# Value and layer-1 key projections as three f32r products of split operands, on eight cores

### What is the reference?

```python
x = x + tanh(g_xattn[0]) * xattn0(layernorm(x), ctx)      # q = LN(x) Wq ; k, v = ctx Wkv ; 16 heads of 16 ; Wc
x = x + tanh(g_ffn[0])   * bitlinear_ffn(layernorm(x))    # weights to -1, 0, 1; activations to 8 bits; gelu
x = x + tanh(g_xattn[1]) * xattn1(layernorm(x), ctx, ctx) # Q, K, V with biases; 16 heads of 16 ; Wo
x = x + tanh(g_ffn[1])   * mole_ffn(layernorm(x))         # W1, relu, W2, each with routed rank-8 experts
```

### Which lines change?

The context (`ctxh`, `ctxl`) and the three weights `wv0`, `wk1`, `wv1` are split into an f32r high part (a copy that rounds) and an f32r low part (the rest), all by GpSimd: `ch`, `cl`, `wh`, `wl`. The parts of `wv0` and `wk1` lie in space of `KS[1]` that is written later. `v` of both layers and `k` of layer 1 add three f32r products, high x high, high x low and low x high, where they had one f32 product; `k` of layer 0 stays f32. The order of calls changes on TensorE, VectorE, ScalarE and GpSimd, and with it the bank table; `keep_clock` issues 37 matmuls instead of 21.

```diff
+        ctxh, ctxl = (sb(n, [P, KT, TK], F32R) for n in ("ctxh", "ctxl"))
+        wv1h, wv1l = (sb(n, [P, KT, D], F32R) for n in ("wv1h", "wv1l"))
+        def stacks(u):
+            return KS[1][:, u, :].rearrange("p (k d) -> p k d", k=KT)
+
+        split = [(wv[0], stacks(4), stacks(5)), (wk[1], stacks(6), stacks(7)), (wv[1], wv1h[:, :, :], wv1l[:, :, :])]
...
+            def ch():
+                for k in range(KT):
+                    pool.wait_ge(ld[f"ctx{k}"], DMA)
+                gp.tensor_scalar(ctxh[:, :, :], ctxT[:, :, :], 1.0, 0.0, ALU.mult, ALU.add).then_inc(done["ch"], 1)
+            def cl():
+                await_done(pool, "ch")
+                gp.tensor_tensor(ctxl[:, :, :], ctxT[:, :, :], raw(ctxh[:, :, :]), ALU.subtract).then_inc(done["cl"], 1)
+            def wh(i):
+                w, high, _ = split[i]
+                pool.wait_ge(ld[("wv0", "wk1", "wv1")[i]], DMA)
+                gp.tensor_scalar(high, w[:, :, :], 1.0, 0.0, ALU.mult, ALU.add).then_inc(done["wh"], 1)
+            def wl(i):
+                w, high, low = split[i]
+                await_done(pool, "wh", i)
+                gp.tensor_tensor(low, w[:, :, :], raw(high), ALU.subtract).then_inc(done["wl"], 1)
...
+            def terms(c, i):
+                _, high, low = split[i]
+                return ((ctxh[:, c, :], high[:, c, :]), (ctxh[:, c, :], low[:, c, :]), (ctxl[:, c, :], high[:, c, :]))
...
+                if L:
+                    await_done(pe, "cl")
+                    await_done(pe, "wl", 1)
+                    for n, (x, w) in enumerate(terms(c, 1)):
+                        last = mm(PS[:, bank("K", L, o), :], w[:, cols], x, start=(c == 0 and n == 0),
+                                  stop=(c == KT - 1 and n == 2))
...
             def v(L, b, t):
...
                 for c in range(KT):
-                    last = mm(PS[:, bank(*use), t * D:(t + 1) * D], ctxT[:, c, tile * P:(tile + 1) * P],
-                              wv[L][:, c, :], start=(c == 0), stop=(c == KT - 1))
+                    for n, (x, w) in enumerate(terms(c, 2 * L)):
+                        last = mm(PS[:, bank(*use), t * D:(t + 1) * D], x[:, tile * P:(tile + 1) * P], w,
+                                  start=(c == 0 and n == 0), stop=(c == KT - 1 and n == 2))
```

GpSimd's new list, and TensorE's at the turn of the layers (from the first layer-1 queries on):

```diff
             begin()
             rstd(0, 0)
+            ch()
             rstd(0, 1)
+            cl()
+            wh(0)
+            wl(0)
+            wq(1, 0, 0)
+            wh(1)
+            wh(2)
             wq(0, 0, 0)
-            wq(1, 0, 0)
+            wl(1)
+            wq(0, 1, 0)
+            wq(1, 0, 1)
+            wq(1, 1, 0)
             wq(0, 0, 1)
-            wq(1, 0, 1)
-            wq(0, 1, 0)
-            wq(1, 1, 0)
+            rstd(1, 0)
+            wq(0, 1, 1)
             bo()
-            wq(0, 1, 1)
-            rstd(1, 0)
+            wl(2)
             wq(1, 1, 1)
...
+            keep_clock(2, 'XT', 2, 0)
+            xt(2, 0)
             ksel_(1, 1)
...
+            q(1, 0, 0)
             q(1, 0, 1)
-            q(1, 0, 0)
...
+            keep_clock(2, 'QSa', 1, 0)
             qsel_(1, 0, 0)
             qsel_(1, 0, 1)
...
+            ksel_(1, 3)
+            keep_clock(1, 'PV', 1, 0, 0)
             s1(1, 0, 0)
             s1(1, 0, 1)
...
+            keep_clock(2, 'MT', 1, 0, 0)
+            dn(1, 1)
             mt(1, 0, 0)
...
+            keep_clock(2, 'PV', 1, 0, 0)
+            ksel_(1, 2)
             s2(1, 0, 0)
...
+            keep_clock(3, 'PV', 1, 0, 0)
             mt(1, 0, 1)
```

More of the change, by code:

```diff
@@ L38 @@
 BANKS = {
[L39 to L44, removed]
[12 rows of a table removed]
-    ('KSa', 1, 0): (3,), ('KSb', 1, 0): (1,), ('KSa', 1, 3): (7,), ('KSb', 1, 3): (2,), ('V1', 1): (5,), ('XQ', 1): (7,),
-    ('XT', 2, 0): (4,), ('UP', 1, 0): (1,), ('Q', 1, 0, 1): (4,), ('Q', 1, 0, 0): (7,), ('UP', 1, 1): (3,),
-    ('KSa', 1, 2): (0,), ('KSb', 1, 2): (2,), ('QSa', 1, 0): (1,), ('QSb', 1, 0): (7,), ('V1', 0): (4,),
[17 rows of a table removed]
+    ('XT', 0, 0): (4,), ('K', 0, 0): (3,), ('K', 0, 1): (4,), ('Q', 0, 0, 0): (2,), ('XT', 0, 1): (0,),
+    ('Q', 0, 0, 1): (6,), ('KSa', 0, 0): (3,), ('KSb', 0, 0): (7,), ('KSa', 0, 1): (4,), ('KSb', 0, 1): (1,),
+    ('QSa', 0, 0): (5,), ('QSb', 0, 0): (2,), ('KSa', 0, 2): (0,), ('KSb', 0, 2): (6,), ('KSa', 0, 3): (1,),
[17 rows of a table added]
+    ('KSb', 1, 1): (3,), ('Q', 1, 0, 0): (4,), ('Q', 1, 0, 1): (5,), ('QSa', 1, 0): (7,), ('QSb', 1, 0): (1,),
[18 rows of a table added]
 }
@@ L92 @@
         1, 5), (1, 1, 6), (1, 1, 7),),
[2 rows of a table removed]
[2 rows of a table added]
         "wsc": ((),),
-        "rc": ((0, 0, 1), (0, 0, 0), (0, 1, 0), (0, 1, 1), (1, 0, 0), (1, 0, 1), (1, 1, 0), (1, 1, 1),),
-        "nr": ((0, 0, 1), (0, 0, 0), (0, 1, 0), (0, 1, 1), (1, 0, 0), (1, 0, 1), (1, 1, 0), (1, 1, 1),),
+        "rc": ((0, 0, 0), (0, 0, 1), (0, 1, 0), (0, 1, 1), (1, 0, 0), (1, 0, 1), (1, 1, 0), (1, 1, 1),),
+        "nr": ((0, 0, 0), (0, 0, 1), (0, 1, 0), (0, 1, 1), (1, 0, 0), (1, 0, 1), (1, 1, 0), (1, 1, 1),),
         "res": ((0, 0), (0, 1), (1, 0), (1, 1),),
         "am": ((0,), (1,),),
[1 row of a table added]
         "qs": ((0,), (1,),),
         "xr": ((0,), (1,),),
[1 row of a table removed]
         "gs": ((0,), (1,),),
[1 row of a table removed]
[1 row of a table added]
         "hs": ((0,), (1,),),
         "hr0": ((0,), (1,),),
[1 row of a table added]
         "g2": ((0,), (1,),),
@@ L137 @@
         "rstd": ((0, 0), (0, 1), (1, 0), (1, 1), (2, 0), (2, 1), (3, 0), (3, 1),),
-        "wq": ((0, 0, 0), (1, 0, 0), (0, 0, 1), (1, 0, 1), (0, 1, 0), (1, 1, 0), (0, 1, 1), (1, 1, 1),),
-        "xb": ((1,), (0,),),
+        "ch": ((),),
+        "cl": ((),),
+        "wh": ((0,), (1,), (2,),),
+        "wl": ((0,), (1,), (2,),),
+        "wq": ((1, 0, 0), (0, 0, 0), (0, 1, 0), (1, 0, 1), (1, 1, 0), (0, 0, 1), (0, 1, 1), (1, 1, 1),),
+        "xb": ((0,), (1,),),
         "brr": ((),),
@@ L370, in _ @@
             rstd(2, 1)
-            xb(0)
+            brr()
             rstd(3, 0)
-            brr()
             rstd(3, 1)
@@ L520, in _ @@
             kh(0, 0)
+            kh(0, 1)
+            qh(0, 0, 0)
             qh(0, 0, 1)
-            qh(0, 0, 0)
-            kh(0, 1)
-            qa(0, 0)
+            xe(0, 1)
             ka(0, 0)
             ka(0, 1)
+            qa(0, 0)
+            ka(0, 3)
             ka(0, 2)
-            xe(0, 1)
             wa(0)
+            qh(0, 1, 0)
+            tgt()
+            qh(0, 1, 1)
+            ve0(0)
+            ex(0, 0, 0)
             ve0(1)
-            qh(0, 1, 0)
-            qh(0, 1, 1)
+            ex(0, 0, 1)
+            qa(0, 1)
+            ex(0, 0, 2)
             wa(1)
[L534 to L537, removed]
-            ex(0, 0, 1)
-            ve0(0)
-            ex(0, 0, 2)
-            wa(3)
             ex(0, 0, 3)
             ex(0, 0, 4)
-            tgt()
             ex(0, 0, 5)
             ue(0, 0, 0)
+            wa(2)
             ex(0, 0, 6)
+            wa(3)
             ex(0, 0, 7)
@@ L558, in _ @@
             ue(0, 1, 0)
-            kh(1, 0)
             ex(0, 1, 6)
             ex(0, 1, 7)
+            kh(1, 0)
+            ue(0, 1, 1)
             xv(0)
             ge(0, 0)
-            ue(0, 1, 1)
             ae(0, 1, 0)
+            ae(0, 1, 1)
             ge(0, 1)
-            ae(0, 1, 1)
+            ka(1, 0)
             hr1(0)
+            tv0(0)
             kh(1, 1)
-            tv0(0)
-            ka(1, 0)
-            ka(1, 3)
-            ka(1, 1)
-            xv(1)
-            xe(2, 0)
-            ge(1, 0)
-            qh(1, 0, 1)
-            qh(1, 0, 0)
-            ge(1, 1)
-            qa(1, 0)
+            xv(1)
+            ge(1, 0)
+            ge(1, 1)
+            xe(2, 0)
+            ka(1, 1)
+            qh(1, 0, 0)
+            qh(1, 0, 1)
+            qa(1, 0)
+            hr1(1)
+            ka(1, 3)
+            tv0(1)
             ka(1, 2)
-            tv0(1)
-            hr1(1)
             ex(1, 0, 0)
             ex(1, 0, 1)
-            ex(1, 0, 2)
             xe(2, 1)
@@ L589, in _ @@
             qh(1, 1, 1)
+            ex(1, 0, 2)
+            qa(1, 1)
             ex(1, 0, 3)
-            qa(1, 1)
             ex(1, 0, 4)
+            ue(1, 0, 0)
             ex(1, 0, 5)
-            ue(1, 0, 0)
             ex(1, 0, 6)
@@ L597, in _ @@
             ex(1, 1, 0)
+            ae(1, 0, 0)
             ue(1, 0, 1)
@@ L600, in _ @@
             ae(1, 0, 1)
-            ae(1, 0, 0)
             ex(1, 1, 2)
@@ L611, in _ @@
             ue(1, 1, 1)
-            ze(0, 0)
             ae(1, 1, 0)
             ae(1, 1, 1)
+            ze(0, 0)
             re(0, 0)
@@ L620, in _ @@
             ze(0, 1)
+            re(1, 0)
             ze(1, 0)
-            re(1, 0)
             re(1, 1)
@@ L865, in _ @@
             stats(0, 0)
-            query_rows()
-            aggr(0, 0)
-            stats(0, 1)
-            norm(0, 0)
```

(334 more changed lines are left out.)

1 line of the change is left out of this document (added), and 88 rows, old and new, of tables (BANKS, TURNS).

### What does the profiler show before the change?

How to read it: one execution, slowest core, us unless ns; L and a number is a source line. 1 busy time by engine, 2 the same in 40 slices (tenths; PEclk the granted TensorE clock), 3 DMA queues, 4 the chain that set the end, 5 groups by cost and what they waited for, 6 DMA issues and landing times.

```text
span 137.9 us, 4024 instructions; the slowest of 8 cores (135.7 to 137.9 us)
## 1 busy us (share of the span) xinstructions
PE 124.2 (90%) x1285; PEld 88.8 (64%) x1285; DVE 90.3 (65%) x196; ACT 74.7 (54%) x128; POOL 23.4 (17%) x33
## 2 busy tenths in 40 slices
PE   4969899899999999998879898899889799999992
PEld 1435546666877756555556565787567678989981
DVE  4513799998687197569988999866896724315041
ACT  1413573688968568991894454654637853122310
POOL 7301000000079540001100023000000682100000
PEclk9999999999999999999999999968999999999999
DMA  2988399800000084500000000000000000000011
GB/s 52 208 249 283 136 247 373 189 13 5 0 5 0 5 299 138 176 0 7 0 0 0 2 5 0 0 5 0 7 0 5 0 7 0 0 0 5 0 38 38
DMA packets 6130, 8.61 MB, mean 62 GB/s; under 512 B 1792, under 2 KB 4224, under 8 KB 5856
## 3 DMA queue, kind: packets, MB, share of 16 engines
q1 hardware_dynamic: 5536, 7.74, 19.1%
q10 hardware_dynamic: 576, 0.62, 1.9%
HBM read 8.10 MB, written 0.26 MB: 61 GB/s over the span
## 4 chain that ended last, share of the span: by engine, by line
PE 70%; DVE 11%; issue 8%; DMA 5%; ACT 2%; POOL 0%; ACTq 0%; DVEq 0%; POOLq 0%
PE PS L1168 12%; PE PS L1151 11%; PE PS L1133 6%; DVE mneg L719 6%; PE PS L1298 6%; PE PS L1056 6%; PE PS L1277 5%; DMA wk_s<-wk 5%; PE PS L1086 4%; PE PS L1195 3%; PE PS L1071 3%; PE PS L1120 2%; PE PS L1259 2%; PE PS L1142 2%; PE PS L1104 1%
## 5 line engine op out<-in xcount | busy, mean ns | idle before, releaser
L719 DVE TENSOR_REDUCE mneg<-PS 128x2 f32<-128x1024 f32 x32 | 37.9, 1220 | 3.8 <-PE PS L1133 3.7
L456 ACT ACTIVATE prob<-PS 128x1024 f32<-128x1024 f32 x32 | 32.0, 1023 | 12.5 <-PE PS L1151 12.2
L1151 PEld LDWEIGHTS PS<-QS,KS 64*128 64x128 f32 x256 | 17.4, 191 | 5.5 <-issue 4.6
L1151 PE MATMUL PS<-QS,KS 64*128 64x128 f32 x256 | 19.8, 281 | 0.7 <-ACT prob L456 0.4
L1168 PE MATMUL PS<-prob,VS 128*32 128x128 f32 x512 | 18.1, 284 | 1.3 <-issue 0.8
L1168 PEld LDWEIGHTS PS<-prob,VS 128*32 128x32 f32 x512 | 13.8, 113 | 4.7 <-issue 4.2
L1133 PE MATMUL PS<-KS,QS 64*128 64x512 f32 x64 | 15.6, 485 | 1.2 <-DVE mneg L719 0.8
L327 POOL TENSOR_TENSOR rs<-rs,mhalf 128x1 f32<-128x1 f32 x8 | 4.4, 548 | 55.4 <-DVE rs L668 55.4
L1133 PEld LDWEIGHTS PS<-KS,QS 64*128 64x128 f32 x64 | 6.4, 187 | 5.9 <-issue 5.4
L1056 PE MATMUL PS<-ctxT_s,wk_s 128*128 128x512 f32 x16 | 8.5, 613 | 1.3 <-DMA wk_s<-wk 1.3
L727 DVE TENSOR_TENSOR QS<-PS,QS 128x256 fp32r<-128x256 f32 x16 | 6.7, 417 | 4.3 <-PE PS L1142 4.3
(11 more groups left out here) (128 smaller groups left out, 185.8 us busy)
## 6 DMA issues: line engine op xcount, KB each, us to landing
w1f<-ffn_w SPq DMA_DIRECT2D x2, 1024.0 KB, 9.5
w2f<-ffn_w SPq DMA_DIRECT2D x2, 1024.0 KB, 11.8
ctxT_s<-ctxT SPq DMA_DIRECT2D x2, 256.0 KB, 7.4
wv_s<-wv SPq DMA_DIRECT2D x2, 256.0 KB, 12.9
wo_s<-wo SPq DMA_DIRECT2D x2, 256.0 KB, 10.5
BRf<-ranks_out SPq DMA_DIRECT2D x1, 480.0 KB, 9.7
X<-x SPq DMA_DIRECT2D x1, 256.0 KB, 3.5
wk_s<-wk ACTq DMA_DIRECT2D x1, 256.0 KB, 7.2
```

What stands on the lines that cost most here:

```text
L456: A.activation(prob[:, n % 4, :, :, :].rearrange("p e k t -> p (e k t)"), PS[:, b:b + 2, :].rearrange("p e c -> p (e c)"), ACT.Exp, scale= ...
L719: V.tensor_reduce(mneg[:, t, u // 2, r:r + 65:64], PS[:, b:b + 2, :], AX.X, ALU.max, negate=True).then_inc(done["mx"], 1)
L1151: last = mm(PS[:, bank("S2", L, t, u) + e, tile * P:(tile + 1) * P], KS[L][rows, u, tile * P:(tile + 1) * P], QS[rows, t, u, :], start=Tru ...
```

### How fast was the old version?

| | |
|---|---|
| time, median of 3 runs | 139.05 us (138.74 to 140.35) |
| the profiled execution | 139.46 us; span 137.9 us on its slowest core |
| spans of the eight cores | 135.7 to 137.9 us |
| TensorE / VectorE / ScalarE / GpSimd busy | 90% / 65% / 54% / 17% |
| the chain that ended last | TensorE 70%, VectorE 11%, issue 8%, DMA 5% |
| value projections, L1086, x32 | 9.0 us |
| key projections, L1056, x16 | 8.5 us |
| matmuls on zeros, L1048, x21 | 7.1 us |
| granted clock in slice 28 of 40 | 6 tenths; 9 in all other slices |
| GpSimd subtraction 32x1280 (L351) / addition 128x256 (L343) | 2895 / 732 ns |

### What was expected?

TensorE was taken to set the pace from 27 to 50 us. About 2 us saved there, 0.5 charged for fillers, 0.5 credited for the clock: 139.05 - 2, about 137; predicted 136.9 us, range 134.7 to 139.3.

### Did it help?

Run time went up by 2.1%.

The changed kernel takes 141.95 us (median of 5 runs, 141.34 to 143.86) where the kernel before takes 139.05. The ratio is 1.021, 95% interval 1.017 to 1.026: 2.9 us slower. Some executions of any of these kernels find several cores at a lower clock and take longer, and the ratios leave them out. Every core's span in the profiled execution is between 138.9 and 139.8 us; before they were 135.7 to 137.9.

The account below looks back on a forecast made before the run.

Parts of the forecast that it names:

- The price of the products: Value calls and layer-1 key calls: 0.7 to 0.85 us per value call, about 0.7 per key call; TensorE loses 2.7 us.
- Perhaps 2 of the 2.7 us lie where TensorE sets the pace: TensorE, busy 22.53 of 23 us from 27 to 50 us: of 2.7 us less work, perhaps 2 shorten the time.
- GpSimd was empty, so its 10 us cost nothing: GpSimd, empty from 13.7 to 38.77 us: some 10 us of splitting fits; quantised weights come 3 to 4 us later, bearably.
- The prediction's own way to the other side: Fillers and late rstd at the layers' turn, maxima slowed from 16 to 27 us: about 141.5 us; slower by over 2% 0.08.
- The reordering is neutral: The changed order of calls was taken as neutral, with no term in the sum.
- The 16 added fillers: 37 fillers against 21: up to 3.4 us, but most where TensorE waits at layer 1's start; 0.5 us charged.
- The lowered clock: Slice 28 on the slowest core: the added fillers may save part of its lowered clock, 0.5 us.

### Why was the prediction wrong?

The forecast was about 137 us, 2 us less; measured were 141.95, 2.9 us more. The main cause is the splitting and the split products together, not the new order of calls. With the new order and plain f32 products the kernel took 139.8 us, 0.2% from the kernel before; with the splitting and the split products added it took 141.95. They were to save 2 us and cost 2.7. About 1.2 us of that is VectorE standing still beside GpSimd's subtraction, about 1.0 a last store that lands late, and the rest is open in part. Of the saving no more than 0.2 us was seen. Below, a full-clock core is one whose mean clock in its execution is 0.995 or more.

- **The price of the products: right.** Forecast were 0.7 to 0.85 us for a value call of six f32r products, where the f32 call took 1.01; the trace shows 0.71 to 0.74 in three calls and 0.91 in one. For half a key projection 0.7 was forecast; measured were 0.79, and 0.96 with plain f32 products.
- **"Perhaps 2 of the 2.7 us lie where TensorE sets the pace": wrong.** The step read TensorE's 22.53 busy us of 23, from 27 to 50 us, as the limit. Only two of the eight value calls lie in that stretch; two stand at 19 to 22 us, among VectorE's maxima, and four at 65 to 78 us, mostly where TensorE is busy 9.58 of 11 us. And what is saved is waited away. With the split products put into the old order, and their preparation kept out of VectorE's way, TensorE was 0.38 us ahead after two value calls at 30.3 us, then waited for VectorE's maxima, and 0.11 us was left at 32.2. The first maximum of either layer, layer 0's last exponential and the last result moved by no more than 0.2 us on full-clock cores, and these ended at 135.9 instead of 136.1 us in the median. TensorE and VectorE take turns in each pair of heads, and a share of busy time of 98% on one did not say that its work was what the other waited for. GpSimd's splitting ran in that kernel too, and a small gain that it ate again is not excluded.
- **"GpSimd was empty, so its 10 us cost nothing": wrong, and this is the largest single loss found.** The work is as large as forecast (9.5 us), but VectorE was not free of it. While GpSimd subtracts the context's high part (2.35 us from 10.83), VectorE's normalisation of the second query tile takes 2.36 us instead of 0.41, and two copies beside the next subtraction take 1.33 us instead of 0.35. The first maximum starts at 20.5 us instead of 18.5. Holding the subtraction back until VectorE had passed its operations between SBUF tiles brought 18.5 us back and the time to 140.7 us: 1.2 of the 2.9 us. The Trainium skill, SBUF — State Buffer, "SBUF: two separate sides", says that GpSimd and some VectorE operations take one shared pair of ports for a whole instruction and that the other "fully blocks". By that rule, the trace agrees in the main: the normalisation, begun 0.14 us after the subtraction, ends 0.15 us behind it, at 13.33 against 13.18 us, though alone it takes 0.41.
- **The prediction's own way to the other side, 141.5 us, came near by luck.** It had slowed maxima from 16 to 27 us, and fillers and a late `rstd` on the path at the turn of the layers. The maxima read PSUM and kept 1.22 us; it was the short operations ahead of them that stood still. The turn was longer by 3.4 us already without any splitting on GpSimd.
- **A loss that the sum didn't have: the last store.** With 16 more fillers and 20 more product records TensorE's list became just long enough for one more block of instructions. This 13th block is loaded at 136.6 us, behind the last instruction that TensorE runs, between the issue of the last store and its first packets. The store then lands 2.8 us after its issue and not 1.7 (core 4; kernel before: 12 blocks, 1.7). Without 20 repeated waits the block was gone and the store took 1.7 us. Full-clock cores ended 1.3 us earlier, 1.0 of it behind the last result's start, though one core's lowered clock kept the time at 142.62 us.
- **"The reordering is neutral": right in the time, not inside.** Alone it changed the time by 0.2% with an interval of 0.4% to each side, and full-clock cores took 0.8 us longer. It gains 2.5 us in layer 0's attention and loses 3.4 at the turn of the layers. Part of that loss is the clip of the quantised weights put ahead of the activations' rounding. With it moved behind, the changed kernel took 141.34 us, and the last result of full-clock cores started 1.1 us earlier. The 16 added fillers, for which half a us was charged, were not taken out alone; those that stand at the turn were busy for 1.2 us, and the eight behind it left that stretch no longer than before (58.7 against 59.2 us).
- **The lowered clock: no half us to see.** The credit was for the fall that the slowest core had before, to 6 and 8 tenths in slices 27 and 28. In the changed kernel one core still falls there, and two others fall at 18 to 22 us, behind the stall. Over 24 executions of the two kernels, the slowest core lay 1.5 us above the full-clock ones before and 1.1 us after in the median, with single values from 0.2 to 3.4 us, so neither a gain nor a loss is shown. With splitting and split products in the old order, which has 21 fillers, two to four cores fell to 0.93 to 0.95 and the kernel took 143.86 us; with the stall removed it was one or two cores and 142.49 us. In the new order with 37 fillers no core of any run fell below 0.97. What brings the fall, and whether the order or the fillers prevent it, is open.

The changed kernel freed of both losses took 140.54 us, ratio 1.013 to the kernel before, where the new order alone has 1.002. That 1.1% (0.8 us on full-clock cores, 137.7 against 136.9) was not isolated. GpSimd's later splitting stands there: the clip takes 1.70 us beside it and 1.45 without, and with that splitting moved ahead the last result of full-clock cores started 0.5 us earlier, though the time did not fall (142.59 us).

### What carries over to other kernels?

Before work is given to an idle GpSimd, look at what VectorE runs in that stretch. Normalisations, clips and copies from SBUF to SBUF stood still here for as long as a GpSimd subtraction lasted; operations that read PSUM did not, and neither did a maximum over an SBUF tile (0.42 us beside GpSimd, 0.41 alone). The same work 4.6 us later was free. And a saving on an engine that is 98% busy is worth something only if the trace shows the other engines waiting for it in that stretch. Here VectorE's maxima ran without a gap from 28.9 to 33.5 us, and the saving turned into waiting for them.
